# Products that nothing reads in TensorE's waits, and an earlier load of a flag, in a graph layer with routed experts

## The chip, the cores and the metric

The kernel runs on 1 core of a Trainium2 chip. The metric is device time in microseconds (us): a median of 776.9 in 3 runs (775.08 to 777.89).

Engines: PE is TensorE (matrix products), PEld its loads of the stationary operand ("weight loads"), DVE is VectorE, ACT is ScalarE, POOL is GpSimd, SP is SyncE, which issues most DMAs. A name with a q behind it (PEldq, POOLq) stands for the engine's sequencer, which reads the instructions, waits for semaphores, branches and hands work to the engine. Line numbers (L568) are those of the kernel before; in the changed kernel the same lines stand 5 to 11 further down.

## The reference

1250 nodes with 512 features, 20000 edges. Two graph convolutions, and then a layer of 8 experts of which each node takes 2:

```
x = x + gnn(layernorm(x), edges, W1, b1, W2, b2)
x = x + ffn(layernorm(x), router, fc1, fc2)

gnn: twice  h = x @ W;  msg = h[row] * dis[row] * dis[col];  out = segment_sum(msg, col) + b
     (self-loops added, dis = 1 / sqrt(degree), relu between the two)
ffn: logits = x @ router_w.T + router_b;  the best 2 of 8, their softmax as weights
     y_e = (silu(h1) * h2) @ fc2[e].T + fc2_b[e],  h1, h2 = halves of x @ fc1[e].T + fc1_b[e]
     out = sum over the 2 chosen experts of weight * y_e
```

## The kernel before

The nodes lie in 10 tiles of 128 rows. The program has two blocks, `graph_block` and `expert_block`; at the end of the first all five engines meet at a barrier: each one drains (waits until its own work is done) and reports, and only then does any of them start the second block. The order inside a block is written by hand, engine by engine, with semaphores between them (`wait_ge`, `then_inc`).

The graph block, as TensorE sees it:

1. Degrees, transposes and `x @ W1` for most tiles (`turn_x`, `h_tile`).
2. **The counts.** A matrix CT of 1280 x 1280 holds how many edges lead from one node to another. It is built in 20 blocks of columns: VectorE makes one-hot rows (`hot`, L949), TensorE multiplies them with one-hots of the sources (L530), ScalarE copies each block out (L710, semaphore `ct_made`).
3. **The branch on the counts' form.** Where a degree is above 4000, the counts are kept as plain f32 (`CTx`), otherwise in a rounded form (`CT`). A flag `many_i` says which. TensorE reads it into a register (`large = pe.value_load(...)`, L546), waits for the last `ct_made`, and branches (`either`, L410). With these inputs it takes the `Else` part, CT.
4. **First aggregation** (`aggregate1`, L568): 12 groups of 20 products of 512 or 256 columns; behind the first group stand 10 products that spread 1/sqrt(degree) over all partitions (L552). Then `h1 @ W2` (L588, 12 products a tile), and a second branch.
5. **Second aggregation** (`aggregate2`, L603), tile by tile. VectorE adds the residual to each finished tile, normalizes it and stores it. Two tiles later TensorE transposes it (L417), ScalarE copies the transposed tile out, and TensorE makes its logits (L616, 8 columns, two instructions for each f32 product). The last two rounds have transposes and logits alone.
6. **The routing.** VectorE picks the best two experts for each node (`choose`) and writes a membership matrix (`mem_b`, semaphore `mem_made`). TensorE sums it over all nodes (L626) and makes each node's rank within its expert (L629, L631). From these VectorE works out each node's place in a list sorted by expert, and makes 20 pairs of one-hots (L1064, L1065), which TensorE multiplies into a table of rows (L638). From the table VectorE makes `next_i` (L1073), and GpSimd gathers the first 128 rows with it (L402). This is its last work ahead of the barrier.

In the expert block VectorE and ScalarE split the weights into an upper and a lower part (L1441, L1335, L1387); TensorE transposes the gathered rows (L1262) and multiplies (L1282), three products for each one of the reference. VectorE prepares six pieces of weight for the first expert before it turns to the first tile's products.

In `either` both forms of a part are written out one behind the other; the second is reached by a jump.

Of the kernel before, what the change touches and what calls it, by code (L numbers as in the profile page):

```python
# [26 lines left out]
P = 128  # L27
# [3 lines left out]
NT = -(-N // P)  # L31
# [32 lines left out]
def build(nc, x, src, dst, W1, b1, W2, b2, rw, rb, wall, fc1b, fc2b, out):  # L64
    rows_dram = nc.dram_tensor("expert_inputs", (N + P, ROW), F32).ap()

    with ExitStack() as ctx:
        def sb(name, shape, dt, c=ctx):
            return c.enter_context(nc.sbuf_tensor(name, shape, dt))

        def sem(name):
            return ctx.enter_context(nc.semaphore(name))

        ps = ctx.enter_context(nc.psum_tensor("ps", [P, 8, 512], F32))

        ident = sb("ident", [P, P], F32)
        xres_at = 64 * -(-nc.sbuf_base // 64)
        sb("xres_room", [P, NT * D + 16], F32)
        xres = nc.alloc_sbuf_tensor_at("xres", [P, NT, D], F32, offset=xres_at)
        tok_i = sb("tok_i", [P, GT], I32)  # L80

        xg = sb("xg", [P, ROW], F32)
        next_i = sb("next_i", [P, 1], I32)
        gstart = sb("gstart", [1, EX + 1], I32)

        with nc.sbuf_tensor("raw", [P, CH, CW], F32) as raw:
            pass

        raw_in = [sem(f"raw_in{c}") for c in range(CH)]  # L90
        rows_stored = [sem(f"rows_stored{i}") for i in range(4)]
        next_set = sem("next_set")
        x_loaded = sem("x_loaded")
        out_stored = sem("out_stored")
        graph_block(nc, ctx, locals())
        expert_block(nc, ctx, locals())

def graph_block(nc, outer, env):
# [7 lines left out]
    with ExitStack() as ctx:  # L107
        def sb(name, shape, dt):
            return ctx.enter_context(nc.sbuf_tensor(name, shape, dt))
# [14 lines left out]
        start = 64 * -(-nc.sbuf_base // 64)  # L124
# [67 lines left out]
        eye_b = sb("eye_b", [P, P], BF16)  # L192
# [3 lines left out]
        many_i = sb("many_i", [1, 1], I32)  # L196
# [10 lines left out]
        ones_b = sb("ones_b", [P, P], BF16)  # L207
# [84 lines left out]
        bank = lambda i: ps[:, i, :]  # L292
        flat = ps[:, :, :].rearrange("p b n -> p (b n)")

        def block_bounds(engine, b):
            _, v = nc.values_load_multi_w_load_instructions(
                rng_i[0:1, b:b + 4, :].rearrange("p b q -> p (b q)"), engines=[engine], min_val=0, max_val=LAST,
                bass_reorder=False,
                skip_runtime_bounds_check_because="no edge lies in a group from LAST on")
            return [(nc.s_assert_within(v[2 * q], 0, LAST - 1, skip_runtime_bounds_check_because="under the end"),  # L300
                     v[2 * q + 1]) for q in range(4)]
# [104 lines left out]
        def _(pe):  # L406

            def either(large, products):
# [3 lines left out]
                with pe.Else():  # L412
                    products(CT, lambda part: part)

            def transposes(t, of, to):
                for k in range(KD):
                    tr = pe.transpose(to[:, k * P:(k + 1) * P], of[:, k * P:(k + 1) * P], ident[:, :])  # L417
                return tr

            def turn_x(t):  # L420
                pe.wait_ge(xn_made, t + 1)
                if t >= 2:
                    pe.wait_ge(xnT_made, t - 1)
                transposes(t, xn[:, t % 2, :], bank(6 + t % 2)).then_inc(xnT_ps, 1)
# [48 lines left out]
            for r in range(PER):  # L473
                mm = pe.matmul(bank(0)[:, ND:ND + NT], sel[:, P - DB - r * DB:2 * P - DB - r * DB], by_row[:, r, :],
                               start=(r == 0), stop=(r == PER - 1))
# [18 lines left out]
            pe.reg_mov(n_hot, 0)  # L494
            pe.wait_ge(ranges_made, 1)
            pe.wait_ge(many_found, 1)
            pe.wait_ge(stat_act, ACT_HOT // ACT_BATCH)
            pe.wait_ge(stat_dve, DVE_PARTS)
            pe.wait_ge(hhi_made, 2)
# [5 lines left out]
            for b in range(NB):  # L505
# [8 lines left out]
                if b >= 2:  # L514
# [6 lines left out]
                          start=True, stop=False, skip_group_check=True)  # L521
                pe.matmul(other[:, 0:1], eye_b[:, :], zero_b[:, :], start=True, stop=False, skip_group_check=True)
                with pe.Fori(first, last, EG) as i:
                    pe.reg_add(n_hot, n_hot, 1)
                    for j in range(EG):
# [3 lines left out]
                        for o, half in ((left, 0), (right, 1)):  # L529
                            mm = pe.matmul(o[:, 0:HOTW // 2], of_source,  # L530
                                           hot[:, j, half * HOTW // 2:(half + 1) * HOTW // 2],
                                           start=False, stop=False, skip_group_check=True)
# [10 lines left out]
                    elif late + 2 < NT:  # L543
                        turn_x(late + 2)

            large = pe.value_load(many_i[0:1, 0:1], min_val=0, max_val=1)  # L546

            def spread_dis():

# [30 lines left out]
            for m in range(NT):  # L580
# [5 lines left out]
                for i, (l, w) in enumerate(((h1hi, Whi), (h1lo, Whi), (h1hi, Wlo))):  # L586
                    for k in range(KD):
                        mm = pe.matmul(bank(5 + m % 2), l[:, k, m * P:(m + 1) * P], w[:, k, :],  # L588
                                       start=(i == 0 and k == 0), stop=(i == 2 and k == KD - 1))
# [3 lines left out]
            def aggregate2(counts, view):  # L593

                for m in range(NT + 3):
                    if m < NT:
                        if m >= 2:
                            pe.wait_ge(agg2_out, m - 1)
                        for i in range(2 * NT):
                            k, part = i % NT, (hhi, hlo)[i // NT]  # L600
                            if m == 0:
                                pe.wait_ge((hhi_made, hlo_made)[i // NT], NT + k + 1)
                            mm = pe.matmul(bank(3 + m % 2), counts[:, k, m * P:(m + 1) * P],  # L603
                                           view(part[:, k, :]), start=(i == 0), stop=(i == 2 * NT - 1))
                        mm.then_inc(agg2_ps, 1)
                    if 2 <= m <= NT + 1:
                        s = m - 2
                        pe.wait_ge(xn_made, NT + s + 1)
                        transposes(s, xn1[:, s % 4, :], bank(6 + s % 2)).then_inc(xnT_ps, 1)
                    if m >= 3:  # L610
                        s = m - 3
                        pe.wait_ge(xnT_made, NT + s + 1)
                        if s >= 3:
                            pe.wait_ge(lg_read, s - 2)
                        for k in range(KD):
                            mm = pe.matmul(bank(LG_BANKS[s % 3])[:, s * EX:(s + 1) * EX], xnT[:, s % 2, k, :],  # L616
                                           rwT[:, k, :], start=(k == 0), stop=(k == KD - 1), skip_group_check=True)
                        mm.then_inc(lg_ps, 1)

            either(large, aggregate2)  # L620

            pe.wait_ge(mem_made, 1)
            mem = mem_b[:, :, :].rearrange("p t e -> p (t e)")
            for t in range(NT):
                mm = pe.matmul(bank(5)[:, 0:EX], ones_b[:, :], mem_b[:, t, :], start=(t == 0),  # L626
                               stop=(t == NT - 1))
            mm.then_inc(sums_ps, 1)
            pe.matmul(bank(2)[:, 0:NT * EX], below[:, :], mem, start=True, stop=False, skip_group_check=True)  # L629
            for s in range(1, NT):  # L630
                mm = pe.matmul(bank(2)[:, s * EX:NT * EX], ones_b[:, :], mem[:, 0:(NT - s) * EX],  # L631
                               start=False, stop=(s == NT - 1), skip_group_check=True)
            mm.then_inc(rank_ps, 1)

            for n in range(TOP * NT):
                k, t = n // NT, n % NT
                pe.wait_ge(spots_made, n + 1)
                mm = pe.matmul(bank(1)[:, 0:GT], at_place[:, k, t, :], in_tile[:, k, t, :],  # L638
                               start=(n == 0), stop=(n == TOP * NT - 1))
            mm.then_inc(table_ps, 1)  # L640

        @block.scalar
        def _(act):
# [857 lines left out]
```

## Time and profile before

| what | us |
|---|---|
| median of 3 runs (lowest, highest) | 776.9 (775.08, 777.89) |
| the profiled execution: its time | 777.02 |
| its span | 775.2 |
| PE busy in the span | 707.8 (91%) |
| PEld busy | 542.7 (70%) |
| DVE busy | 484.8 (63%) |
| ACT busy | 265.9 (34%) |
| POOL busy | 102.2 (13%) |

### The profile page before, as it was taken

Reading aid. Unit: us, or ns where it says so; the run is one execution under the profiler, and the core shown is the slowest. Engines: PE = TensorE matmul, PEld = TensorE weight load, DVE = VectorE, ACT = ScalarE, POOL = GpSimd, SP = SyncE. Lnnn points to the kernel's source line nnn. Section 1 sums busy time; section 2 is a strip of 40 time slices with the busy share of each in tenths; the row PEclk is TensorE's granted clock in tenths of the full one; section 3 lists DMA queues with packets and bytes.
Section 4 is the critical chain, followed back from the end, with each engine's and each line's share of the span. In section 5 each row is a group of like instructions: output and inputs, shape, how many; then the busy total and the mean of one; then the engine's idle time right before and its main releaser. Section 6 shows DMA issues by size and latency. Waiting matters only on the chain.

```text
span 775.2 us, 10826 instructions
## 1 busy us (share of the span) xinstructions
PE 707.8 (91%) x3555; PEld 542.7 (70%) x3555; DVE 484.8 (63%) x995; ACT 265.9 (34%) x379; POOL 102.2 (13%) x83
## 2 busy tenths in 40 slices
PE   3876999799999995779999999999999999999993
PEld 1533545488987883567888887788878788888882
DVE  6888779723328668765468468467777785365432
ACT  5574122233420112442144154144555552141121
POOL 3000000000000000222111222122222232111111
PEclk9998999989999996689999999999999999999997
DMA  6000010000008320722291491576675842242111
GB/s 237 2 0 0 1 38 18 2 1 1 1 2 332 142 97 24 276 65 41 54 376 44 117 343 21 192 264 224 225 256 193 294 154 41 49 169 42 27 27 28
DMA packets 22970, 85.66 MB, mean 110 GB/s; under 512 B 4458, under 2 KB 4714, under 8 KB 15760
## 3 DMA queue, kind: packets, MB, share of 16 engines
q1 hardware_dynamic: 17216, 71.62, 24.5%
q0 software_dynamic: 5712, 13.48, 9.0%
q8 instruction: 26, 0.43, 0.2%
q14 instruction: 16, 0.13, 0.0%
HBM read 72.85 MB, written 12.24 MB: 110 GB/s over the span
## 4 chain that ended last, share of the span: by engine, by line
PE 55%; DVE 2%; issue 0%; ACT 0%; DVEq 0%; POOL 0%; POOLq 0%; ACTq 0%
PE ps L1282 51%; PE ps L1262 5%; DVE wlo_a L1387 1%; POOL out L1221 0%; DVE xlo L1368 0%; DVE ysb L1375 0%; ACT xhi L1330 0%; ACT ysb L1326 0%; DVE a L1402 0%; ACT t L1341 0%; DVEq L1457 0%; DVEq L1177 0%; DVEq L1176 0%; DVEq L1373 0%; DVE row_i L1436 0%
## 5 line engine op out<-in xcount | busy, mean ns | idle before, releaser
L1282 PE MATMUL ps<-whi,xlo 128*128 128x512 f32 x384 | 108.6, 405 | 0.0
L1282 PE MATMUL ps<-whi,xhi 128*128 128x512 f32 x384 | 105.6, 397 | 0.7 <-ACT xhi L1330 0.7
L1343 ACT ACTIVATE ahi<-ps 128x512 fp32r<-128x512 f32 x48 | 28.8, 600 | 168.2 <-PE ps L1262 168.2
L1282 PEld LDWEIGHTS ps<-whi,xhi 128*128 128x128 f32 x384 | 72.7, 190 | 18.0 <-ACT xhi L1330 1.1
L1282 PEld LDWEIGHTS ps<-whi,xlo 128*128 128x128 f32 x384 | 71.6, 192 | 15.0
L949 DVE TENSOR_SCALAR hot<-iota,key 128x640 bf16<-128x640 f16 x208 | 66.8, 381 | 16.1 <-PE ps L530 12.0
L1387 DVE TENSOR_TENSOR wlo_a<-raw,whi 128x2048 fp32r<-128x2048 f32 x33 | 74.3, 2285 | 1.5 <-ACT whi L1335 1.4
L1228 POOL DMA_INDIRECT xg<-expert_inputs,next_i x25 | 40.5, 1618 | 260.2 <-DVE next_i L1382 260.2
L1282 PE MATMUL ps<-wlo_a,xhi 128*128 128x512 f32 x256 | 71.2, 400 | 0.0
L530 PE MATMUL ps<-hot,stat_s 128*128 128x320 bf16 x416 | 67.5, 309 | 3.1 <-issue 0.7
L1221 POOL DMA_INDIRECT out<-ysb,row_i x25 | 53.1, 2123 | 97.9 <-ACT ysb L1326 97.9
L1406 DVE TENSOR_TENSOR alo<-ps,ahi 128x512 fp32r<-128x512 f32 x48 | 33.1, 691 | 51.2 <-ACT ahi L1343 51.2
L1282 PE MATMUL ps<-whi,alo 128*128 128x512 f32 x192 | 58.3, 404 | 0.0
L1282 PEld LDWEIGHTS ps<-wlo_a,xhi 128*128 128x128 f32 x256 | 49.4, 193 | 11.8
L1335 ACT ACTIVATE whi<-raw 128x2048 fp32r<-128x2048 f32 x31 | 56.9, 1905 | 0.0
L530 PEld LDWEIGHTS ps<-hot,stat_s 128*128 x416 | 34.8, 100 | 30.3 <-issue 17.5
L1393 DVE TENSOR_TENSOR t<-ps,bias 128x512 f32<-128x512 f32 x48 | 33.0, 688 | 35.2 <-PE ps L1282 35.2
L1282 PE MATMUL ps<-whi,ahi 128*128 128x512 f32 x192 | 55.0, 408 | 0.0
L1398 DVE TENSOR_TENSOR a<-ps,bias 128x512 f32<-128x512 f32 x48 | 33.1, 689 | 33.3 <-PE ps L1282 33.3
L435 PE MATMUL ps<-Wg,xnT 128*128 128x512 f32 x80 | 41.1, 654 | 6.9 <-ACT xnT L662 4.2
L1282 PE MATMUL ps<-wlo_a,ahi 128*128 128x512 f32 x152 | 41.6, 396 | 0.0
L1282 PEld LDWEIGHTS ps<-whi,alo 128*128 128x128 f32 x192 | 36.2, 189 | 7.5
(211 smaller groups left out, 1031.1 us busy)
## 6 DMA issues: line engine op xcount, KB each, us to landing
raw<-in_wall SPq DMA_DIRECT2D x33, 1024.0 KB, 5.9
raw_b<-in_wall SPq DMA_DIRECT2D x15, 1024.0 KB, 6.1
bias<-in_fc1b SPq DMA_DIRECT2D x8, 1024.0 KB, 8.1
xres<-in_x SPq DMA_DIRECT2D x3, 768.0 KB, 6.3
expert_inputs<-xn SPq DMA_DIRECT2D x9, 256.0 KB, 2.3
out<-xres SPq DMA_DIRECT2D x9, 256.0 KB
Wg<-in_W SPq DMA_DIRECT2D x2, 1024.0 KB, 8.0
bias<-in_fc2b SPq DMA_DIRECT2D x8, 256.0 KB, 8.4
```

Source lines behind the costliest of these rows:

```text
L435: return pe.matmul(bank(H_BANKS[t]), xnT[:, t % 2, k, :], Wg[:, k, :], start=(k == 0), stop=(k == KD - 1))
L530: mm = pe.matmul(o[:, 0:HOTW // 2], of_source, hot[:, j, half * HOTW // 2:(half + 1) * HOTW // 2], start=False, stop=False, skip_group_che ...
L949: v.tensor_scalar(hot[:, j, :], iota[:, :], key[:, j:ET][:, bass.ds(i, 1)], float(-HOTW * b), ALU.subtract, ALU.is_equal).then_inc(hot_mad ...
L1221: pool.indirect_dma_start(out, bass.IndirectOffsetOnAxis(row_i[:, :], 0), ysb[:, :], None, compute_op=ALU.add).then_inc(y_added, 16)
L1228: pool.indirect_dma_start(xg[:, :], None, rows_dram, bass.IndirectOffsetOnAxis(next_i[:, :], 0)).then_inc(x_loaded, 16)
L1262: tr = pe.transpose(to[:, k * P:(k + 1) * P], of[:, k * P:(k + 1) * P], ident[:, :])
L1282: mm = pe.matmul(o, l[:, k, :], w(e, c)[:, k, :], start=start and n == 0, stop=stop and n == len(steps) - 1)
L1335: act.activation(chunk(upper(e, c)), loaded(e, c), ACT.Copy).then_inc(hi_act, 1)
L1387: v.tensor_tensor(chunk(lower(e, c)), loaded(e, c), chunk(upper(e, c)), ALU.subtract)\
L1393: v.tensor_tensor(t1[:, q, :], bank(2 * q), bias[:, e % 2, q, 0, :], ALU.add)\
L1398: v.tensor_tensor(a[:, q, :], bank(2 * q + 1), bias[:, e % 2, q, 1, :], ALU.add)\
L1406: v.tensor_tensor(alo[:, q, :, :].rearrange("p k n -> p (k n)"), bank(4 + q), ahi[:, q, :, :].rearrange("p k n -> p (k n)"), ALU.subtract)\
```

## The change

A new helper `turn_over(b, n)` issues n products of a 128 x 128 identity with a matrix of ones, both bf16, into PSUM bank b. Nothing reads them, and they wait for nothing. The bank is each time one that is free at that point. The helper is called at these places of TensorE's program: 40 products behind the last block of the counts; 14 ahead of the transposes in each of the last two rounds with transposes; 30 ahead of the sums; 36 ahead of the table; 60 behind the table. Besides, the load of the flag into TensorE's register is moved from behind the counts to a place ahead of them.

```diff
+            def turn_over(b, n):
+
+                for _ in range(n):
+                    pe.matmul(bank(b)[:, 0:P], eye_b[:, :], ones_b[:, :], start=True, stop=True)
+
...
             pe.wait_ge(many_found, 1)
+            large = pe.value_load(many_i[0:1, 0:1], min_val=0, max_val=1)
             pe.wait_ge(stat_act, ACT_HOT // ACT_BATCH)
...
-            large = pe.value_load(many_i[0:1, 0:1], min_val=0, max_val=1)
+            turn_over(7, 40)
...
                     if 2 <= m <= NT + 1:
                         s = m - 2
+                        if m >= NT:
+                            turn_over(5, 14)
                         pe.wait_ge(xn_made, NT + s + 1)
...
             either(large, aggregate2)
 
 
+            turn_over(5, 30)
             pe.wait_ge(mem_made, 1)
...
+            turn_over(3, 36)
             for n in range(TOP * NT):
...
             mm.then_inc(table_ps, 1)
+            turn_over(3, 60)
```

TensorE's instructions between the last block of the counts and the branch to the first aggregation, before (each MATMUL has its own weight load, which has no row of its own here):

```order
L523 COMPARE_AND_BRANCH
L534 MATMUL ps<-zero_b,eye_b 128x1
L535 MATMUL ps<-zero_b,eye_b 128x1
L546 TENSOR_LOAD many_i
L546 ISA x2
L410 COMPARE_AND_BRANCH [waits ct_made]
```

The same place now:

```order
L529 COMPARE_AND_BRANCH
L540 MATMUL ps<-zero_b,eye_b 128x1
L541 MATMUL ps<-zero_b,eye_b 128x1
L418 MATMUL ps<-ones_b,eye_b 128x128 x40
L410 COMPARE_AND_BRANCH [waits ct_made]
```

The load and its two register instructions are gone from here, and 40 products stand ahead of the branch. The load is now ahead of the counts, where TensorE waits for the one-hots of the sources.

TensorE's instructions in the last rounds of the second aggregation (`xn` here is the normalized tile, `xnT` its transposed copy), before:

```order
L616 MATMUL ps<-rwT,xnT 128x8 x3
L417 MATMUL ps<-ident,xn_85 128x128 [waits xn_made]
L417 MATMUL ps<-ident,xn_85 128x128 x3
L616 MATMUL ps<-rwT,xnT 128x8 [waits lg_read,xnT_made]
L616 MATMUL ps<-rwT,xnT 128x8 x3
L417 MATMUL ps<-ident,xn_85 128x128 [waits xn_made]
```

The same place now:

```order
L624 MATMUL ps<-rwT,xnT 128x8 x3
L418 MATMUL ps<-ones_b,eye_b 128x128 x14
L422 MATMUL ps<-ident,xn_85 128x128 [waits xn_made]
L422 MATMUL ps<-ident,xn_85 128x128 x3
L624 MATMUL ps<-rwT,xnT 128x8 [waits lg_read,xnT_made]
L624 MATMUL ps<-rwT,xnT 128x8 x3
L418 MATMUL ps<-ones_b,eye_b 128x128 x14
L422 MATMUL ps<-ident,xn_85 128x128 [waits xn_made]
```

Ahead of the transposes of each of the last two tiles stand 14 products; what is behind them keeps its order.

TensorE's instructions at the end of the graph block, from the last ranks on, before:

```order
L631 MATMUL ps<-mem_b,ones_b 128x16
L631 MATMUL ps<-mem_b,ones_b 128x8
L638 MATMUL ps<-in_tile,at_place 128x35 [waits spots_made] x20
L107 UNCONDITIONAL_BRANCH
L1258 UNCONDITIONAL_BRANCH [waits barrier_Pool_Activation_PE_DVE_SP_release]
```

The same place now:

```order
L640 MATMUL ps<-mem_b,ones_b 128x16
L640 MATMUL ps<-mem_b,ones_b 128x8
L418 MATMUL ps<-ones_b,eye_b 128x128 x36
L648 MATMUL ps<-in_tile,at_place 128x35 [waits spots_made] x20
L418 MATMUL ps<-ones_b,eye_b 128x128 x60
L107 UNCONDITIONAL_BRANCH
L1269 UNCONDITIONAL_BRANCH [waits barrier_Pool_Activation_PE_DVE_SP_release]
```

36 products stand ahead of the table's, and 60 between the table and TensorE's part in the barrier (its drain and its report, which have no row in this list, stand at L107).

## Rows read from the trace of the kernel before

**Rows 1.** The page: its head, the granted clock in 40 slices, the last chain.

```profile
span 775.2 us, 10826 instructions
...
PEclk9998999989999996689999999999999999999997
...
PE 55%; DVE 2%; issue 0%; ACT 0%; DVEq 0%; POOL 0%; POOLq 0%; ACTq 0%
```

**Rows 2.** Stretches: length, busy time of five engines, PEclk, DMA share, GB/s.

```profile
154.00:156.00 2.00, 0.68 (x2) 0.59 (x3) 0.00 (x0) 0.00 (x0) 0.00 (x0) 0.68 0.00 0
160.00:162.00 2.00, 2.00 (x7) 1.53 (x7) 0.00 (x0) 0.00 (x0) 0.00 (x0) 0.62 0.00 0
294.00:296.00 2.00, 2.00 (x15) 2.00 (x13) 1.09 (x9) 1.75 (x2) 0.00 (x0) 0.66 0.60 197
304.00:306.00 2.00, 1.20 (x6) 0.62 (x6) 2.00 (x13) 0.00 (x0) 0.00 (x0) 0.50 0.04 8
320.00:322.00 2.00, 2.00 (x6) 1.61 (x5) 2.00 (x2) 2.00 (x2) 1.03 (x1) 0.51 0.95 342
338.00:340.00 2.00, 2.00 (x8) 1.57 (x7) 1.38 (x2) 0.00 (x0) 0.00 (x0) 0.74 0.02 4
```

**Rows 3.** Timeline, TensorE, first aggregation: start, length, what [idle before <- releaser].

```profile
150.49 0.16 PE L535 MATMUL ps<-zero_b,eye_b 128*128 128x1 bf16 x1
155.32 4.64 PE L568 MATMUL ps<-CT,hhi 128*128 128x512 f32 x10 [4.67 <-issue]
...
162.89 2.39 PE L552 MATMUL ps<-diag,ones_f 128*128 128x128 f32 x20
165.04 2.53 PE L568 MATMUL ps<-CT,hhi 128*128 128x512 f32 x10
...
169.67 2.43 PE L568 MATMUL ps<-CT,hhi 128*128 128x512 f32 x10
```

**Rows 4.** Sequencer at L546, L410: count, ns min/median/max, first to last start.

```profile
L546 PEldq SEQ_ASSERT  x1: 28/28/28, 151.1 to 151.1; - x1
...
L410 PEldq COMPARE_BRANCH  x2: 3832/4434/5036, 151.4 to 230.3; - x2
```

**Rows 5.** Timeline of the last tiles and the routing; last, the table's line.

```profile
290.69 0.50 PEld L417 LDWEIGHTS ps<-ident,xn 128*128 128x128 f32 x4
291.17 0.97 PEld L616 LDWEIGHTS ps<-rwT,xnT 128*128 128x128 f32 x8
293.54 0.42 PEld L417 LDWEIGHTS ps<-ident,xn 128*128 128x128 f32 x4 [1.40 <-DVE xn L1023]
293.93 2.87 PEld L616 LDWEIGHTS ps<-rwT,xnT 128*128 128x128 f32 x16
298.35 0.35 PEld L626 LDWEIGHTS ps<-mem_b,ones_b 128*128 128x128 bf16 x10 [1.55 <-DVE mem_b L1033]
298.89 0.22 DVE L1040 RECIPROCAL wts<-mx 128x10 f32<-128x10 f32 x1 [0.51 <-PE ps L626]
...
L638 PE MATMUL ps<-in_tile,at_place x20: 211/213/215, 302.3 to 309.1; 128*128 128x35 f16 x20
```

**Rows 6.** Drains ahead of the barrier, columns as in rows 4.

```profile
L107 PEldq DRAIN  x1: 267/267/267, 309.1 to 309.1; - x1
...
L107 POOLq DRAIN  x1: 3857/3857/3857, 310.5 to 310.5; - x1
```

**Rows 7.** Timeline, start of the expert block.

```profile
314.62 2.37 DVE L1441 CAST whi<-raw 128x2048 fp32r<-128x2048 f32 x2 [4.71 <-PEq L107]
317.25 2.07 PE L1282 MATMUL ps<-whi,xhi 128*128 128x512 f32 x4 [0.69 <-ACT xhi L1330]
...
333.92 1.12 PE L1262 MATMUL ps<-ident,a 128*128 128x128 f32 x4 [4.95 <-DVE a L1402]
```

**Rows 8.** Timeline, weight loads of the rank products.

```profile
298.64 0.46 PEld L631 LDWEIGHTS ps<-mem_b,ones_b 128*128 128x128 bf16 x9
```

**Rows 9.** Timeline, TensorE, first products of the last tile of the second weights.

```profile
230.97 1.07 PE L588 MATMUL ps<-Whi,h1hi 128*128 128x512 f32 x4
```

## The prediction

> **What bounds the kernel now.** I read the page first. The chain that ended last runs through TensorE for 55% of the span, and the strip of granted clock shows two dips where it is far below full speed: one short (about 155 us), one long (about 295 to 322 us, then again near 335) [rows 1]. So I looked at the clock in stretches of 2 us. It falls from 2.4 to 1.2 GHz between 154 and 156, at 154.7, and is back at 161.5; it falls again at 294.6 and is back at 322.0; a last rise comes at 339.0 (a mean of 0.62 over 160 to 162 means 1.52 us at half speed) [rows 2]. Next the timeline around the first dip: the last product of the counts ends at 150.65, and the first of the aggregation starts at 155.32 after 4.67 us of idling [rows 3]. What fills these 4.67 us is seen in the sequencer's own records: the load of the counts' form is over at 151.1, and the branch on it, which also waits for the last copy of the counts, starts at 151.4 and takes 3.83 us [rows 4]. The aggregation is TensorE work almost without a pause up to 289, so what is lost here is lost at the end.
>
> For the routing I read TensorE's weight loads and who ended its waits [rows 5], and for the end of the graph part the drains at the barrier: every engine joins, and the last is GpSimd, whose drain starts at 310.5 and lasts 3.86 us, to 314.36; TensorE's ended at 309.37 [rows 6]. All engines start the expert part at 314.6; VectorE then prepares weights without a pause, and TensorE waits for it until 333.92 [rows 7]. So a later barrier costs its full delay, while a faster TensorE between 317 and 329 gains nothing.
>
> **The change, part by part.** Times are those of the profiled execution: span 775.2, whole time 777.02, which is 0.1 above the median of the runs shown, 776.9.
>
> *The load moved ahead.* It ends 0.3 us before the branch's other wait is met [rows 4], so its going gains nothing; at its new place TensorE waits for the sources' one-hots, ahead of the counts, which hides it. Zero.
>
> *The price of one product* (128 columns, bf16, own weight load) stands in no row. The nearest is the chain of rank products: 9 loads in 0.46 us at 1.2 GHz, each load itself 0.10, so 45 ns from one to the next for 48 columns on average, 5 ns more than 48 columns at 1.2 GHz [rows 8]. That gives 0.112 us at 1.2 GHz and 0.058 at 2.4. The lower end is bare streaming, 0.053. The upper end is the 128-column f32 product of the spread, 20 in 2.39 us, 0.12 [rows 3]. I take 0.058, as the rank row has the same type and the same full weight load.
>
> The Trainium skill, TensorE: Matmul & The Clock Gate, section Back-to-back issue gap, gives some 81 ns for a sustained pair of weight load and 128-column product. By that the time would come to about 777.0 (an estimate from the Trainium skill's figure); no run here shows such a pair, and the rank row speaks for less.
>
> *Forty products behind the counts.* They run from 150.55 to 152.9, under the branch. Is the branch held up? They are 80 instructions. At 230.3 the second such branch started while all 12 products of the last weight tile, 24 instructions, were still to run: the first of them started at 230.97 [rows 4, 9]. So the sequencer does go past queued work, by at least 24. By 151.4 the array will have taken 15 products, 30 instructions; with 50 queued the branch is on time, with 24 it is 0.8 us late. I take on time. The idle stretch then shrinks from 4.67 to 2.4 us. In the trace the clock fell 4.1 us after the last product, so I expect it to stay. The gain: the first 20 products took from 155.32 to 162.89, 7.57 us; the next 20, at full clock, from 165.04 to 169.67, 4.63 [rows 3]. Difference 2.94. This run's cold stretch (6.2 us from the restart) is the longest of three, the others being 4.7 and 5.1 [rows 2, 7]; scaled to their mean, 5.3, the gain is 2.5.
>
> *Twice fourteen in the last tiles, thirty before the sums.* By weight loads, with place one's gain left aside: the transposes of the ninth tile now start at 290.69; fourteen products put them at 291.50. Transposes and logits take 1.45 us, to 292.95; the second fourteen end at 293.76. The last tile's transposes, which waited for VectorE until 293.54, thus come 0.2 late. From there transposes and 16 logit loads took 3.26 us, most of it cold; at the earlier rate (0.121 each) it is 0.48 + 1.94 = 2.42, to 296.18, against 296.80: 0.6 gained. The choice of experts behind it shifts with it, so the sums may start 0.6 earlier, at 297.75. The thirty products take 1.74 and end at 297.76: just in time. VectorE waits for the sums [rows 5], so the routing gains 0.6, if the clock holds.
>
> *Thirty-six before the table.* 2.1 us (4.0 cold) in a wait of 3; the table is paced by VectorE, 20 products in 7.2 us [rows 5], and late products catch up. Zero.
>
> *Sixty behind the table.* Here I expect a loss. The table's products are short and far apart; in this stretch the engine is busy 1.2 of 2 us and the clock at 0.50 [rows 2], and though it begins at full speed after the change, it will have fallen again before the table ends: it fell at 294.6 in no idle stretch, but among short products of transposes and logits. The sixty therefore start cold, at 309.1 - 0.6 + 0.1 = 308.6. With a rise after 5.3 us, 47 are done by then, the other 13 take 0.75: end 314.65, with the last drain 314.85. With a rise after 4.7 or 6.2: 314.5 or 315.3. GpSimd's drain, 0.6 earlier, would be over at 313.76. TensorE becomes the last at the barrier, which moves from 314.36 to 314.85: the routing's 0.6 is gone, and 0.5 (0.2 to 0.9) lost besides. A warm TensorE after the barrier is worth nothing, as VectorE bounds that stretch.
>
> *Sum.* 777.02 - 2.94 + 0.5 = 774.6 with this run's stretch, 775.0 with the mean one. I take 774.8.
>
> **The rivals.**
> (1) *The sixty don't hold the barrier*, because the clock holds through the table or rises sooner. For: the products are dense. Against: the 0.50 during the table. Then GpSimd is last at 313.76: 774.8 - 1.1 = 773.7.
> (2) *The clock falls in the last tiles all the same*, as it did at 294.6 among transposes and short products; the two fourteens are short pieces between them. Then the logits end at 297.0, thirty products take 3.36, the sums start at 300.2 instead of 298.35, and with the sixty behind them the barrier comes about 2.95 late: 777.02 - 2.5 + 2.95 = 777.5.
> (3) *The change doesn't do what it says*: the clock falls in the 2.4 us that remain behind the forty. For: at 292 to 294 a wait of 1.4 us was enough, with little work around it. Against: here dense work stands on both sides. Then only the 0.5 at the barrier remains: 777.5.
> (4) *Slower: a product is dear.* 118 of them stand in chains (14, 14, 30, 60). At 0.12 each at full clock (0.174 cold) the sums are 3.0 late, the sixty last 8.9, the barrier is 6.9 late: 777.02 - 2.7 + 6.9 = 781.2. From 0.08 on it eats the whole gain. For: that f32 row. Against: the rank row, 5 ns over bare streaming. The 81 ns of the Trainium skill's TensorE page, named above, would be at this very point.
> (5) *The branch waits behind the forty.* It would start at 152.9, the aggregation at 156.7, 3.8 us after the last product, and the clock would fall as before: 777.02 + 1.4 + 0.5 = 778.9. Against: the branch at 230.3.
>
> The Trainium skill bears on (5): by TensorE: Matmul & The Clock Gate, section Architectural detail, TensorE's queue holds 64 instructions. By it the branch is on time, and the sum stays as it is; the 24 of the trace agree as far as they go.
>
> **How the numbers follow.** Forecast 0.45, spread 773.9 to 775.7; (1) 0.12; (2) 0.13; (3) 0.13; (4) 0.12, a good half of it above 779; (5) 0.05. What a measurement of this kernel can tell from no change is about 0.3%, 2.3 us: faster means below 774.6, slower above 779.2. Faster: not quite 0.6 of the forecast and all of (1), 0.39, say 0.40. Slower: 0.09, nearly all (4). Within: 0.51. The range takes in (2) and (3) at its upper end and (1) at its lower: 773.0 to 777.9, leaving out most of (4) and (5) and a little below.
>
> **What would show it.** After the counts: granted clock 1.00 throughout, the branch's record starting within 0.3 us of the last copy of the counts, the first 20 products of the aggregation in 4.7 us. In the last tiles: logits at 0.12 each, the sums 0.6 earlier against the end of the second aggregation. At the barrier: TensorE's drain ending after GpSimd's, by 0.5 to 1.5. The price of a product can be read off the forty. The forecast is wrong if the clock shows 0.5 between 151 and 162, if a product costs over 0.07, or if GpSimd still ends the barrier.

## The result, and the profile after

The changed kernel takes 772.49 us in the median of 20 runs (770.99 to 774.58). The kernel before, run 20 times by then, has a median of 774.86 (772.91 to 779.45); the three runs shown ahead of the prediction, 776.9 in the median, were among its slower ones. The ratio, which is that of the means, is 0.9964, 95% interval 0.9952 to 0.9975: 2.8 us faster (1.9 to 3.7); the medians lie 2.4 apart. The forecast was 774.8 against 776.9, 2.1 faster. The size of the change was about right, the time itself lies 0.5 us below the lower end of the range, 773.0.

The page after, its head and the granted clock in 40 slices (before: [rows 1]):

```profile
span 769.8 us, 11214 instructions
...
PEclk9998999999999997989999999999999999999998
```

The short dip near 155 us is gone, and the long one is shorter. TensorE's timeline behind the counts (start, length, what, idle before), to be laid beside [rows 3]:

```profile
150.52 0.16 PE L541 MATMUL ps<-zero_b,eye_b 128*128 128x1 bf16 x1
150.55 2.39 PE L418 MATMUL ps<-ones_b,eye_b 128*128 128x128 bf16 x40
155.49 2.58 PE L574 MATMUL ps<-CT,hhi 128*128 128x512 f32 x10 [2.55 <-issue]
...
160.18 2.39 PE L558 MATMUL ps<-diag,ones_f 128*128 128x128 f32 x20
```

The forty take 0.056 us each ((2.39 - 0.22) / 39). The first 20 products of the aggregation need 4.69 us instead of 7.57. TensorE's sequencer at the branches, as in [rows 4] (count, ns min/median/max, first and last start):

```profile
L410 PEldq COMPARE_BRANCH  x2: 3327/3482/3637, 151.8 to 227.5; - x2
```

The first branch starts at 151.8, 0.4 us after the last copy of the counts, and takes 3.64 us. The second takes 3.33 instead of 5.04, and this shows in TensorE's work. Before, and after:

```profile
235.43 2.56 PE L603 MATMUL ps<-hhi,CT 128*128 128x512 f32 x10 [1.58 <-ACT hhi L747]
```

```profile
230.99 2.48 PE L609 MATMUL ps<-hhi,CT 128*128 128x512 f32 x10
```

There is no idle time before the second aggregation now. (The row of before names ScalarE's `hhi`, but that copy ended at 234.57, and the branch, from 230.3 on, at 235.34: the branch was the last.) The last tiles and the routing after, TensorE's weight loads, as in [rows 5]:

```profile
287.25 0.42 PEld L422 LDWEIGHTS ps<-ident,xn 128*128 128x128 f32 x4
...
288.44 0.88 PEld L418 LDWEIGHTS ps<-ones_b,eye_b 128*128 128x128 bf16 x14
289.28 0.42 PEld L422 LDWEIGHTS ps<-ident,xn 128*128 128x128 f32 x4
289.67 1.92 PEld L624 LDWEIGHTS ps<-rwT,xnT 128*128 128x128 f32 x16
291.43 1.77 PEld L418 LDWEIGHTS ps<-ones_b,eye_b 128*128 128x128 bf16 x30
293.16 0.35 PEld L635 LDWEIGHTS ps<-mem_b,ones_b 128*128 128x128 bf16 x10
```

The 16 logit loads take 1.92 us instead of 2.87, and the sums start 3.88 us after the last tile's transposes instead of 4.81. Then the clock (stretches as in [rows 2]; PEclk is the third number from the end):

```profile
296.00:298.00 2.00, 0.58 (x3) 0.29 (x3) 1.90 (x12) 0.00 (x0) 0.00 (x0) 0.99 0.26 18
298.00:300.00 2.00, 1.10 (x6) 0.56 (x6) 2.00 (x13) 0.00 (x0) 0.00 (x0) 0.50 0.00 0
306.00:308.00 2.00, 2.00 (x22) 2.00 (x21) 0.00 (x0) 0.00 (x0) 0.71 (x1) 0.50 0.30 44
308.00:310.00 2.00, 1.70 (x26) 1.56 (x25) 0.20 (x1) 0.00 (x0) 0.17 (x2) 0.95 0.22 89
```

It falls at 298, early in the table, and comes back at 308, four microseconds into the sixty. The drains at the barrier, as in [rows 6]:

```profile
L107 POOLq DRAIN  x1: 3915/3915/3915, 305.3 to 305.3; - x1
L107 PEldq DRAIN  x1: 1170/1170/1170, 308.4 to 308.4; - x1
```

GpSimd's ends at 309.2, TensorE's at 309.6: TensorE is now the last. In the expert part TensorE starts on the first tile's second half at 328.91, 19.2 us after the barrier; it was 19.4 [rows 7].

To compare executions I cut each trace at the same places. The letters e1 to e12 are the experiments of the next section. All numbers are us, read from the timelines: A is the start of the last product of the counts; B from there to the spread (L552 before); C from there to the first product of the second aggregation; D from there to the last tile's transposes; E to the sums; F to the barrier; G to the first transposes of the experts' products (333.92 before); H the rest.

| execution | A | B | C | D | E | F | G | H | span |
|---|---|---|---|---|---|---|---|---|---|
| before | 150.49 | 12.40 | 72.54 | 58.11 | 4.81 | 16.15 | 19.42 | 441.28 | 775.2 |
| after | 150.52 | 9.66 | 70.81 | 58.29 | 3.88 | 16.54 | 19.21 | 440.89 | 769.8 |
| e1, load only | 149.07 | 11.42 | 70.88 | 58.15 | 4.17 | 16.21 | 19.36 | 440.74 | 770.0 |
| e2, forty only | 150.23 | 9.36 | 71.16 | 58.13 | 4.04 | 16.18 | 19.44 | 440.66 | 769.2 |
| e3, no sixty | 150.04 | 11.36 | 70.82 | 58.23 | 3.87 | 16.18 | 19.43 | 440.57 | 770.5 |
| e4, last tiles only | 153.04 | 10.63 | 71.10 | 58.17 | 3.88 | 16.18 | 19.44 | 441.46 | 773.9 |
| e5, sixty only | 150.94 | 10.71 | 71.16 | 58.14 | 5.20 | 16.95 | 19.22 | 440.98 | 773.3 |
| e6, eighty, no sixty | 153.11 | 13.55 | 70.81 | 58.23 | 3.88 | 16.22 | 19.45 | 440.35 | 775.6 |
| e7, expert wait filled | 150.32 | 9.72 | 71.15 | 58.13 | 3.88 | 16.20 | 19.44 | 439.06 | 767.9 |
| e8, early fill | 148.94 | 15.30 | 70.81 | 58.24 | 3.88 | 16.23 | 19.45 | 439.25 | 772.1 |
| e9, wide products | 150.37 | 9.54 | 70.81 | 58.29 | 3.88 | 16.21 | 19.41 | 439.19 | 767.7 |
| e10, wide and early | 148.69 | 9.42 | 70.81 | 58.26 | 3.88 | 16.24 | 19.45 | 439.25 | 766.0 |
| e11, eighty early | 148.43 | 11.87 | 72.21 | 58.17 | 3.88 | 16.14 | 19.44 | 439.26 | 769.4 |
| e12, no thirty-six | 150.06 | 11.02 | 71.06 | 58.18 | 3.88 | 16.20 | 19.45 | 439.15 | 769.0 |

The profiled pair differs by 5.4 us, twice what the timed runs show. B and E (3.7 shorter) and F and G (together 0.2 longer) are the stretches where the products act. C (1.7) and part of H (0.4) are not, and the first experiment, which has no products, has 1.0 of B's and 0.6 of E's difference as well.

### The profile page after: what moved, and what is told of

The parts are those of the page before. It is cut to its first block, busy times and chain, and to the rows that moved or that the text cites. A ratio compares the mean times of both kernels' runs of the same rounds, so it can differ in the third digit from the quotient of the medians.

```text
span 769.8 us, 11214 instructions
## 1 busy us (share of the span) xinstructions
PE 713.2 (93%) x3749; PEld 549.0 (71%) x3749; DVE 484.6 (63%) x995; ACT 265.9 (35%) x379; POOL 102.1 (13%) x83
## 4 chain that ended last, share of the span: by engine, by line
PE 55%; DVE 2%; issue 0%; ACT 0%; POOL 0%; DVEq 0%; POOLq 0%; ACTq 0%
PE ps L1293 51%; PE ps L1273 5%; DVE wlo_a L1398 1%; DVE whi L1452 0%; POOL out L1232 0%; DVE ysb L1386 0%; DVE xlo L1379 0%; ACT ysb L1337 0%; DVE a L1413 0%; ACT t L1352 0%; ACT xhi L1341 0%; DVEq L1468 0%; DVEq L1188 0%; DVEq L1187 0%; DVE next_w L1389 0%
## 5 line engine op out<-in xcount | busy, mean ns | idle before, releaser
L1293 PEld LDWEIGHTS ps<-whi,xlo 128*128 128x128 f32 x384 | 71.1, 190 | 15.3 <-DVE xlo L1379 0.6
```

The costliest lines, as they stand in the source:

```text
L1293: mm = pe.matmul(o, l[:, k, :], w(e, c)[:, k, :], start=start and n == 0, stop=stop and n == len(steps) - 1)
```

## The experiments

All ratios are to the kernel before on the same chip; each of the twelve kernels was timed in 5 rounds.

**e1: only the load moved.** All five `turn_over` calls are left out of the changed kernel.

```diff
-            turn_over(7, 40)
...
-            turn_over(3, 60)
```

> Only the load of the flag is moved; no products. Theory A (the parts act as forecast, and the profiled execution of before was a slow one by chance: its second branch took 5.04 us and showed a gap of 1.58): time equal to before within 0.3%; the second branch takes 3.3 to 5 us here too, by chance. Rival B (the moved load or the new layout of the code shortens the second branch for good): 1.5 us faster, second branch near 3.3 us with no gap behind it.

Measured: 774.47 us, ratio 0.9998 (0.9977 to 1.0019). No cost of the load can be told at either place. The trace is the more telling result. This program differs from the one before in where three register instructions stand, and its profiled span is 770.0 instead of 775.2:

```profile
span 770.0 us, 10826 instructions
...
L410 PEldq COMPARE_BRANCH  x2: 3503/3535/3567, 150.0 to 227.8; - x2
...
153.65 4.63 PE L573 MATMUL ps<-CT,hhi 128*128 128x512 f32 x10 [4.42 <-issue]
```

Its second branch took 3.50 us and is hidden, the counts ended 1.4 us earlier, and each cold stretch has another length (B, E and H of the table). So two programs whose times agree have profiled spans 5 us apart, and the execution profiled before was slow in nearly every one of these places. The timed runs show that such differences come by chance: the 12 of e1 lie between 771.8 and 777.0, the 35 of the kernel before beside them between 772.3 and 778.8, and the slowest of these had a mean granted clock of 0.957 over its span, the fastest 0.966. Rival B is unlikely, but not out: a gain of 1.5 us is a ratio of 0.9981, just inside the interval. The moved load alone doesn't make the branch short, as e11, which has it too, shows (4.69 us, with 1.24 of idling behind it). How long the second branch usually is in the kernel before, no second profile shows.

**e2: only the forty** (the other four calls left out).

> Load moved, and only the 40 products behind the counts. Theory A: granted clock 1.00 from 150 to 162, first 20 products of the aggregation in 4.7 us instead of up to 7.6, so 1.7 to 2.9 us faster than before, near 2.4 in the median; the dip from 295 to 322 stays. Rival B: 3.5 to 4.5 faster, as the second branch is short as well. Rival C (the gain of the whole change sits in the routing, and the forty only move the cold stretch): under 1 us.

Measured: 773.28, ratio 0.9977 (0.9957 to 0.9998): 1.8 us faster (0.2 to 3.3). In its trace there is no dip behind the counts, and B is 9.36. Rival C is out by the trace, where the cold stretch is gone and not moved (the time's interval would leave it room). Rival B's 3.5 lies outside the interval. The gain is at the lower end of what I had expected.

**e3: all but the sixty.**

> The change without the 60 products behind the table. Theory A: GpSimd's drain ends the barrier again, 0.4 us (0.2 to 0.9) earlier than in the changed kernel; time 3.2 us below before, so 0.4 below the changed kernel or the same within what can be measured. Rival D (a warm TensorE at the start of the expert part is worth something): 0.5 us or more slower than the changed kernel.

Measured: 771.30, ratio 0.9953 (0.9934 to 0.9973). That is 0.9 us below the changed kernel by the ratios, but the intervals overlap; that the sixty cost that much isn't shown. In the trace GpSimd ends the barrier again (F 16.18 instead of 16.54). It also shows something else, behind the forty:

```profile
155.11 4.14 PE L574 MATMUL ps<-CT,hhi 128*128 128x512 f32 x10 [2.65 <-issue]
...
154.00:156.00 2.00, 0.89 (x3) 0.80 (x4) 0.00 (x0) 0.00 (x0) 0.00 (x0) 0.92 0.00 0
156.00:158.00 2.00, 2.00 (x6) 1.52 (x5) 0.00 (x0) 0.00 (x0) 0.00 (x0) 0.50 0.03 8
158.00:160.00 2.00, 2.00 (x7) 1.56 (x7) 0.00 (x0) 0.00 (x0) 0.00 (x0) 0.73 0.00 0
```

Here the clock did fall, at 155.7, with the same forty products ahead of it and an idle stretch of 2.65 us, hardly longer than the 2.55 of the changed kernel, where it did not. The length of the idle stretch doesn't decide it: in e7 below it held through 2.64 us, in e12 it fell with 2.30. So the forty prevent the dip in some executions and not in others. That would explain a gain of 1.8 instead of 2.5, though e2's interval takes in both.

**e4: only the last tiles** (14, 14 and 30).

> Load moved, and only the products in the last tiles and ahead of the sums (14, 14, 30). Theory A: the clock holds to the sums, the logits take 0.12 us each, and the stretch from the last tile's transposes to the sums is 0.6 to 0.9 us shorter: 0.6 to 0.9 us faster than before, which is within 0.3%. Rival E (the fillers delay as much as the clock gives): no change in that stretch. Rival C: 2 us or more faster.

Measured: 773.80, ratio 0.9986 (0.9966 to 1.0007). E is 3.88, as in the changed kernel, against 4.81, 4.17, 4.04 and 5.20 in the four traces without these products (before, e1, e2, and e5, whose sixty come later). So the fillers take 0.2 to 1.3 off this stretch, and the more so the earlier the clock would have fallen: 2.1 us after the last tile's transposes began in e2, 1.9 in e1, 1.1 before, 0.7 in e5. Rivals E and C are out by the trace; the time agrees, without telling it from nothing, or from C's 2 us.

**e5: only the sixty.**

> Load moved, and only the 60 products behind the table. Theory A: they start at 1.2 GHz, end 0.35 us after GpSimd's drain and put the barrier back by that much; a warm TensorE gives 0.2 back by VectorE's wait of 333.9: 0.1 us slower than before, not to be told from no change. Rival D (without them the change would be slower, since the expert part starts warm): 0.5 us or more faster than before.

Measured: 774.22, ratio 0.9988 (0.9969 to 1.0008): no change that can be told. The trace has both halves of the expectation:

```profile
L107 POOLq DRAIN  x1: 3848/3848/3848, 308.3 to 308.3; - x1
L107 PEldq DRAIN  x1: 1520/1520/1520, 311.4 to 311.4; - x1
```

TensorE drains until 312.9, GpSimd until 312.15: F is 16.95, 0.8 more than without. G is 19.22 instead of 19.4: in the changed kernel, where it is 19.21, the eight transposes behind the barrier take 1.06 us instead of 1.94, and ScalarE's copy is there when VectorE asks for it. Net loss 0.6 here, 0.15 in the changed kernel (0.35 and 0.2). Rival D is out by the trace; the time alone, whose interval goes down to 2.4 us faster, doesn't refute it.

**e6: eighty instead of forty, no sixty.**

```diff
-            turn_over(7, 40)
+            turn_over(7, 80)
```

Measured: 774.85, ratio 0.9990 (0.9970 to 1.0009), 2.9 us slower than e3 by the ratios; I had expected 0 to 1.

```profile
L410 PEldq COMPARE_BRANCH  x2: 3305/3513/3721, 156.6 to 234.0; - x2
...
153.13 4.63 PE L418 MATMUL ps<-ones_b,eye_b 128*128 128x128 bf16 x80
160.39 4.14 PE L574 MATMUL ps<-CT,hhi 128*128 128x512 f32 x10 [2.63 <-issue]
```

The branch started 3.5 us after the last product of the counts, as the reading of 36 queued instructions said (64 would give 2.7): at 156.6 62 products are done and 18 are left. But the expectation that no dip is left was wrong. TensorE still idles 2.63 us, and in this execution the clock fell behind it. The aggregation starts 7.3 us after the last product of the counts, in e3 5.1: these 2.2 us are most of the 2.9; the rest is inside the noise. The gap is as in e3 (2.65): it is the branch (3.7 us) less the 18 products still to run when it starts (0.056 us each, 1.0), and more products behind the counts only put the branch off.

**e7: the experts' wait filled.** No sixty; and 18 f32 products of the identity with itself in TensorE's wait for VectorE in the first expert's first tile.

```diff
                 product(bank(3), xhi, xlo, 3, (0, KD), stop=False)
+                if new and e == 0:
+                    for _ in range(18):
+                        pe.matmul(bank(5)[:, 0:P], ident[:, :], ident[:, :], start=True, stop=True)
                 turn(0)
```

> The change without the 60, and 18 f32 products of the identity with itself (36 instructions, about 4.3 us) in TensorE's wait for VectorE in the first expert's first tile. Theory: that wait ends in a dip in each profile so far (cold for 3 to 5 us after it); without the dip the stretch from the first transposes of products to the end is 1.5 to 2.5 us shorter, so about 0.7% below before. Rival: the wait is longer than the products and the clock falls in what is left: equal to e3_no_sixty.

Measured: 770.93, ratio 0.9938 (0.9921 to 0.9954). The clock is 1.00 from there to TensorE's last product:

```profile
322.86 4.18 PE L1309 MATMUL ps<-ident 128*128 128x128 f32 x36
328.84 0.66 PE L1272 MATMUL ps<-ident,a 128*128 128x128 f32 x4 [1.79 <-DVE a L1415]
...
328.00:330.00 2.00, 1.16 (x7) 1.07 (x8) 1.29 (x2) 0.47 (x1) 1.53 (x1) 1.00 0.02 4
```

H is 439.1 instead of 440.4 to 441.5 in the traces without these products: 1.3 to 2.4 us, about as expected, and as short in all later traces, which have them too. By the ratios it is 1.2 us below e3; these intervals overlap, so the stretch in the trace carries this result. Behind the counts the clock held here, with as long an idle stretch as in e3:

```profile
155.38 2.56 PE L574 MATMUL ps<-CT,hhi 128*128 128x512 f32 x10 [2.64 <-issue]
```

**e8: products ahead of the counts too.** As e7, with 72 products in TensorE's wait for the sources' one-hots; the wait for GpSimd's part, which stood behind the others, comes ahead of them.

```diff
+            pe.wait_ge(pool_made, 18)
+            turn_over(0, 72)
             pe.wait_ge(stat_act, ACT_HOT // ACT_BATCH)
...
-            pe.wait_ge(pool_made, 18)
```

> As e7_expert_fill, and 72 products (4 us) in TensorE's wait for the sources' one-hots ahead of the counts. In all profiles the clock falls in that wait (66 us) and the first blocks of the counts run at half speed, 0.53 us a pair of one-hots against 0.32 of VectorE. Theory: 1 to 2.4 us faster than e7_expert_fill. Rival: the counts are bound by VectorE in sum, and the ends of the blocks come no earlier: equal to e7_expert_fill.

Measured: 773.79, ratio 0.9974 (0.9961 to 0.9986): 2.8 us slower than e7, neither of the two. The dip at 66 is gone and the counts end 1.4 us earlier (148.94). But then:

```profile
154.48 0.73 PE L575 MATMUL ps<-CT,hhi 128*128 128x512 f32 x2 [3.12 <-issue]
157.41 1.01 PE L575 MATMUL ps<-CT,hhi 128*128 128x512 f32 x2 [2.21 <-issue]
```

Behind the branch TensorE got two products and idled another 2.2 us with no wait that the profile shows; the clock fell, and B became 15.3.

**e9: wide products behind the counts.** As e7, with 20 products of 512 columns for the 40 of 128.

```diff
-            turn_over(7, 40)
+            for _ in range(20):
+                pe.matmul(bank(7), eye_b[:, :], stat_s[:, 0:4, :].rearrange("p a n -> p (a n)"),
+                          start=True, stop=True)
```

> As e7_expert_fill, but the 40 products behind the counts are 20 products of 512 columns (about 0.22 us each). If the sequencer holds some 36 instructions, 18 products, ahead of TensorE, then narrow products (0.056 us) cover only 1 us of the branch's 3.6, whatever their number, and wide ones cover all of it: the branch starts on time, TensorE's idle stretch behind the counts is under 0.5 us instead of 2.6, no dip follows in any run, 0.3 to 1 us faster than e7_expert_fill in the median. Rival (the queue counts otherwise, or wide products hold up the branch): the branch starts later than 1.6 us after the last product of the counts and the time is no better.

Measured: 769.18, ratio 0.9931 (0.9907 to 0.9954).

```profile
L410 PEldq COMPARE_BRANCH  x2: 3410/3636/3862, 151.3 to 227.2; - x2
...
150.39 4.48 PE L553 MATMUL ps<-stat_s,eye_b 128*128 128x512 bf16 x20
155.24 2.56 PE L576 MATMUL ps<-CT,hhi 128*128 128x512 f32 x10 [0.37 <-issue]
```

The branch starts at 151.3, on time, and 0.37 us of the 4.67 are left. The forecast of the mechanism holds in this trace; that no run has a dip there isn't shown, and the 0.5 us against e7 can't be told from nothing.

**e10: wide and early.** As e9, with e8's 72 products.

> As e9_wide, and the 72 products ahead of the counts. In e8_early_fill the counts ended 1 to 1.5 us earlier, but behind the branch TensorE got 2 products and then idled another 2.2 us. Theory (the jump landed just ahead of the end of a fetched piece of code, as the number of instructions ahead of it had grown by 144): with 40 instructions less the target lies elsewhere, the second idle stretch is gone, and the kernel is 1 to 2 us faster than e9_wide. Rival (the early products themselves cost it): the second idle stretch stays.

Measured: 767.41 us (766.84 to 767.83), ratio 0.9893 (0.9876 to 0.9910): 8.3 us faster than before, 2.9 below e9 by the ratios, more than the 1 to 2 expected; the start of the counts' last product (A) is 1.7 earlier than in e9. The second idle stretch is gone:

```profile
148.72 4.48 PE L554 MATMUL ps<-stat_s,eye_b 128*128 128x512 bf16 x20
153.44 2.56 PE L577 MATMUL ps<-CT,hhi 128*128 128x512 f32 x10 [0.25 <-issue]
```

This version beats both kernels, and its six runs lie within 1 us, where the 11 of the kernel before spread over 4 on the same chip. In its trace the clock is at 1.00 behind the counts and in the expert part; of the dips whose lengths differed from trace to trace, the one during the table (299 to 316) is left.

**e11: eighty early instead of seventy-two.** As e8, with 16 instructions more ahead of the jump.

> As e8_early_fill with 80 instead of 72 products ahead of the counts: 16 instructions more ahead of the jump's target. Theory of the code's place: the target now lies behind the end of the piece, the second idle stretch of 2.2 us behind the branch is gone, and the time is 3 to 5 us below e8_early_fill. Rival: same time as e8_early_fill, second idle stretch as before.

Measured: 769.49, ratio 0.9919 (0.9898 to 0.9939), 4.3 us below e8 by the ratios.

```profile
L410 PEldq COMPARE_BRANCH  x2: 4278/4484/4691, 149.7 to 227.8; - x2
...
154.03 3.57 PE L575 MATMUL ps<-CT,hhi 128*128 128x512 f32 x10 [3.19 <-issue]
...
232.51 2.57 PE L610 MATMUL ps<-hhi,CT 128*128 128x512 f32 x10 [1.24 <-ACT hhi L758]
```

With eight more products that nothing reads the second idle stretch is gone, so the early products themselves didn't cause it. That it hung on where the code of the jump's target lies is the theory that foresaw this; where the code lies wasn't seen. Both branches are longer here (4.28 and 4.69); why is open.

**e12: without the thirty-six.** As e7 without the call ahead of the table.

> As e7_expert_fill without the 36 products ahead of the table. Forecast: the clock falls during the table with or without them, and VectorE paces it; same time as e7_expert_fill. Rival: the sums and ranks or the table are slower without them, 0.5 us or more.

Measured: 770.75, ratio 0.9934 (0.9915 to 0.9952), the same as e7 (0.9938). In both traces 16.2 us pass from the sums to the barrier, so the thirty-six are worth nothing there. Behind the counts the clock fell in this trace, at 156.1:

```profile
154.78 3.56 PE L574 MATMUL ps<-CT,hhi 128*128 128x512 f32 x10 [2.30 <-issue]
```

## Why the prediction was wrong

**The step that failed is the base of the sum.** "Times are those of the profiled execution: ... whole time 777.02, which is 0.1 above the median of the runs shown, 776.9." Both numbers were from the slow part of a spread that three runs hid: 20 runs of the same kernel have a median of 774.86, so this term was 2.2 us too large. I took 777.02 less the gains for the new time, rescaled one cold stretch to a mean, and left all the others at the length they happened to have. Among them was the second branch: "almost without a pause up to 289" passed over the 1.58 us that TensorE idled behind it. e1 shows the size of this: nearly the same instructions, 5 us shorter in another execution, with A 1.4, B 1.0, C 1.7, E 0.6 and H 0.5 smaller. The forecast gain of 2.1 from 774.86 gives 772.8, 0.3 above what was measured. The range had no term for the base at all, though the three runs shown already spread over 2.8 us. None of the three signs that the prediction named as refuting it appeared in the changed kernel's trace; it failed where it had set no sign.

That the gain of 2.1 comes near 2.8 is in part luck: the terms below were off in both directions, the forty too large, the last tiles too small, the loss at the barrier too large.

**The forty**: mechanism right, size probably over-estimated. The first 20 products take 4.69 us in the changed kernel, as forecast (4.63). But I gave the dip's return 0.13 as a rival of its own, (3), instead of pricing it into the gain; of the five traces with forty narrow products and an undisturbed branch (after, e2, e3, e7, e12) two have it (e3 and e12). Measured gain 1.8 (0.2 to 3.3) instead of 2.5 (e2).

**The branch on time**: off by 0.4 us. "With 50 queued the branch is on time, with 24 it is 0.8 us late"; the trace held evidence for 24, and about 36 is what the sequencer hands out ahead: 17 products were left when the branch started in the changed kernel, 18 in e6. Rival (5), that it waits behind all forty, is refuted. The Trainium skill, TensorE: Matmul & The Clock Gate, section Architectural detail, gives 64 for the queue; for pairs of a weight load and a product the traces here show 34 to 36, and the measurement decides.

**The price of a product**: 0.056 us instead of 0.058, so rival (4) falls. The Trainium skill's figure of some 81 ns for a pair of weight load and 128-column product (same page, section Back-to-back issue gap) isn't met here: 194 pairs were recorded, 0.056 apart at 2.4 GHz and 0.107 at 1.2.

**The last tiles and the sums**: 0.6 forecast, 0.93 in the trace against the execution profiled before, 0.2 to 1.3 against all four without these products. I had counted a delay of 0.2 for the last tile's transposes, and there was none: from the spread to them (C and D) it is 129.1 us, in e1, e2 and e5 129.0 to 129.3. The clock held, so rival (2) didn't come about; in e3, e4 and e6 to e12 it held too. The thirty ended just in time, as forecast: their loads end at 293.20, the sums start at 293.16.

**The thirty-six**: zero, as forecast (e12). **The load**: nothing that can be told from zero, as forecast (e1, 1.8 us faster to 1.5 slower).

**The sixty**: they start cold, as forecast, the clock is back 4.2 us later, sooner than the three earlier rises, and TensorE ends 0.35 behind GpSimd instead of 1.1. F, which starts at the sums, is 0.4 longer than without the sixty; the forecast that fits this is 1.1, from GpSimd's 313.76 to 314.85, so this loss was over-estimated by 0.7. "A warm TensorE after the barrier is worth nothing" was wrong by 0.2 us (G). Rival (1) is refuted by the drains.

## What to carry to other kernels

A profile of one execution is one draw: before a sum is made on it, its own time belongs beside a dozen timed runs, and what differs between traces (here clock dips and branches) goes into the range. To keep TensorE's clock up across a branch, count what its queue can hold and make the products long: some 18 wide ones covered nearly all of a branch of 3.9 us here (e9), while narrow ones cover 1 us however many there are (e3, e6). Look for idle stretches in which another engine works for several microseconds and dense TensorE work follows (here the wait for VectorE in the first expert, and the one ahead of the counts); filling the stretch ahead of the table's sparse products gained nothing (e12).

## What the runs showed of the hardware that I had not expected

A jump taken by TensorE's sequencer costs 3.3 to 5.0 us in the 14 traces here, and differs between nearly equal programs (3.83 and 5.04 before, 3.57 and 3.50 in e1); whether it differs between runs of one program isn't shown, as none was profiled twice. In the same place, a kernel with eight products less ahead of the jump idled twice (3.12 and 2.21 us, e8) where another idled once (3.19, e11). The Trainium skill, Runtime: NRT & Kernel Launch, section Instruction fetch mechanics, says that code is read ahead in pieces of 256 instructions and in order only, so that a jump out of what is held waits for a fetch; by that, as I read it, a target just ahead of a piece's end would wait for two. The idle stretches of e8, e10 and e11 fit this, but it isn't shown: I didn't locate the pieces' ends.

The clock fell with an idle stretch of 2.65 us in e3 and 2.30 in e12, and not with 2.55 in the changed kernel and 2.64 in e7; and in e1 the rise in the expert part came 3.1 us after work began, against 5.1 before. The same kernel was several microseconds faster or slower from run to run with nothing changed in it (772.9 to 779.5 in 20 runs of the one before); with the waits filled the six runs of e10 lay within 1 us.
